# Two similarity layers: the second layer's centred rows summed with float32 matmuls only

### Which function is being tuned?

```python
def conv(x):                       # x: (2, 256, 256, 384) float32
    s = box_sum(x, 2, 5)           # over w
    num = box_sum(s * s, 3, 20)    # over channels
    d = box_sum(box_sum(x * x, 2, 5), 3, 20)
    return nan_to_num(num / (d * norm), nan=1.0)

x = x + conv(gn(x))
x = x + conv(gn(x))
```

### Which lines change?

It takes the cutting away: the two subtractions on VectorE, their two semaphores, the bf16 copy of the band matrix, and the bf16 branch in `rows_summed`. All 64 blocks of layer 1 now make `s_ps` with 8 float32 matmuls, as layer 0 does.

```diff
@@ rows_summed (TensorE)
-                    data = centred[q % 2]
-                    thirds = rows_in_thirds(q)
-                    if thirds:
-                        pe.wait_ge(rows_low_cut, rows_cut_until(q))
...
-                                if thirds:
-                                    parts = (top_half_rows(data[:, :, 0:n])[:, half_row],
-                                             top_half_rows(rows_mid)[:, half_row], rows_low[:, half_row, :])
-                                    band = band_wb[:, j, at:at + WN]
-                                else:
-                                    parts, band = (data[:, half_row, 0:n],), band_w[:, 0, j, at:at + WN]
-                                for i, part in enumerate(parts):
-                                    last = nc.tensor.matmul(s_ps[0:n, into:into + WN], part, band,
...
+                                last = nc.tensor.matmul(s_ps[0:n, into:into + WN],
+                                                        centred[q % 2][:, (2 * b + r) * HALVES + j, 0:n],
+                                                        band_w[:, 0, j, at:at + WN], start=(r == 0 and j == 0),
+                                                        stop=(r == 1 and j == HALVES - 1), skip_group_check=True)
@@ VectorE
-                def cut_rows_mid(q):
-                    k = rows_cut_until(q) - 1
-                    dve.wait_ge(rows_centred, q + 1)
-                    if k >= 1:
-                        dve.wait_ge(s_summed, q - CUT_EVERY + 1)
-                    rows = centred[q % 2][:, :, 0:IN[1]]
-                    nc.vector.tensor_tensor(rows_mid, rows, top_half_rows(rows), ALU.subtract
-                                            ).then_inc(rows_mid_cut, 1)
-
-                def cut_rows_low(q):
-                    dve.wait_ge(rows_mid_cut, rows_cut_until(q))
-                    nc.vector.tensor_tensor(rows_low, rows_mid, top_half_rows(rows_mid), ALU.subtract
-                                            ).then_inc(rows_low_cut, 1)
...
-                        nc.vector.tensor_copy(band_wb[:], band_w[:, 0, :, :])
                         nc.vector.tensor_copy(band_b[:], band_c[:])
                         extra_terms()
                     cut_mid(start)
-                    if layer == 1:
-                        cut_rows_mid(start + 1)
-                        cut_rows_low(start + 1)
...
-                        if q + 2 < end and rows_in_thirds(q + 2):
-                            cut_rows_mid(q + 2)
                         approach(q)
                         refine(q)
-                        if q + 2 < end and rows_in_thirds(q + 2):
-                            cut_rows_low(q + 2)
```

More of the change, by code:

```diff
@@ L45 @@
 RECIPS = 3
-CUT_EVERY = 2
 TINY = 2.0 ** -100
@@ L56, in top_half @@
     return tile.bitcast(BF16).rearrange("p (n two) -> p n two", two=2)[:, :, 1]
-def top_half_rows(rows):
-    return rows.bitcast(BF16).rearrange("p s (c two) -> p s c two", two=2)[:, :, :, 1]
 def similarity_layers_kernel(nc, x, bands_w, bands_c, mix, out):
@@ L118, in similarity_layers_kernel @@
         band_b = sb("band_b", [P, sum(OUT)], BF16)
-        band_wb = sb("band_wb", [P, HALVES, W], BF16)
         identity = sb("identity", [P, P])
@@ L128, in similarity_layers_kernel @@
             "p (j n) -> p j n", j=HALVES) for i in range(2))
[L129 to L132, removed]
         t_ps = ctx.enter_context(nc.psum_tensor("t_ps", [P, 2 * BANK], F32))
@@ L161, in similarity_layers_kernel @@
         rows_squared = sem("rows_squared")
-        rows_mid_cut = sem("rows_mid_cut")
-        rows_low_cut = sem("rows_low_cut")
         t_summed = sem("t_summed")
@@ L184, in place @@
             return q // NBLOCK, tiles[tile_of(visit) % SLOTS][:, e * BSEG:(e + 1) * BSEG, :]
[L186 to L191, removed]
         def landed(tile, n):
@@ L468, in rows_summed @@
                                 into = b * BANK + r * W + at
-                                half_row = (2 * b + r) * HALVES + j
-                                if thirds:
-                                    parts = (top_half_rows(data[:, :, 0:n])[:, half_row],
-                                             top_half_rows(rows_mid)[:, half_row], rows_low[:, half_row, :])
-                                    band = band_wb[:, j, at:at + WN]
-                                else:
-                                    parts, band = (data[:, half_row, 0:n],), band_w[:, 0, j, at:at + WN]
-                                for i, part in enumerate(parts):
-                                    last = nc.tensor.matmul(s_ps[0:n, into:into + WN], part, band,
-                                                            start=(r == 0 and j == 0 and i == 0),
-                                                            stop=(r == 1 and j == HALVES - 1 and i == len(parts) - 1),
-                                                            skip_group_check=True)
+                                last = nc.tensor.matmul(s_ps[0:n, into:into + WN],
+                                                        centred[q % 2][:, (2 * b + r) * HALVES + j, 0:n],
+                                                        band_w[:, 0, j, at:at + WN], start=(r == 0 and j == 0),
+                                                        stop=(r == 1 and j == HALVES - 1), skip_group_check=True)
                     last.then_inc(s_summed, 1)
```

### What did one profiled run look like?

The page is one execution under the profiler, slowest core; times in us unless marked ns, Lnnn a source line. Parts: engine busy times, 40 slices in busy tenths (PEclk is TensorE's granted clock), DMA queues, the critical chain, the costliest instruction groups (busy, mean ns, idle before and its releaser), DMA issues.

```text
span 1078.0 us, 23121 instructions; the slowest of 8 cores (1074.3 to 1078.0 us)
## 1 busy us (share of the span) xinstructions
PE 869.3 (81%) x9498; PEld 854.5 (79%) x9498; DVE 941.4 (87%) x1126; ACT 697.1 (65%) x1176; POOL 827.7 (77%) x388
## 2 busy tenths in 40 slices
PE   0000489999999999999993888988989989899886
PEld 0000389999999999999992888888889888889886
DVE  4888768999999999999997999988998999998996
ACT  0000268888888888888871767766776767767674
POOL 0000169999999999999973888988889888888886
PEclk9999999999999999999996999999999999999998
DMA  9999001444444420000000043233334411111013
GB/s 286 339 339 336 10 2 81 163 162 162 162 162 162 162 82 2 2 2 2 2 2 0 2 162 148 114 143 142 112 151 162 162 82 82 81 82 81 36 48 162
DMA packets 9320, 123.30 MB, mean 114 GB/s; under 512 B 1152, under 2 KB 1408, under 8 KB 2048
## 3 DMA queue, kind: packets, MB, share of 16 engines
q1 hardware_dynamic: 9216, 121.82, 30.4%
HBM read 69.91 MB, written 51.90 MB: 113 GB/s over the span
## 4 chain that ended last, share of the span: by engine, by line
PE 57%; DVE 26%; DMA 9%; issue 4%; ACT 3%; POOL 1%; SPq 0%; POOLq 0%; DVEq 0%; ACTq 0%
PE t_ps L448 17%; PE s_ps L477 16%; PE num_ps L514 16%; DMA tile<-x_dram 9%; DVE extra_addnum L669 8%; PE den_ps L497 8%; DVE extra_addden L664 7%; DVE shared L624 3%; DVE den_ps L617 3%; DVE stats L552 2%; ACT top L346 2%; DVE lane_mv L560 1%; DVE mid L655 0%; SPq L228 0%; PE num_ps L433 0%
## 5 line engine op out<-in xcount | busy, mean ns | idle before, releaser
L274 POOL TENSOR_TENSOR centred<-tile,mean_row 128x1024 f32<-128x1024 f32 (+1 forms) x128 | 295.5, 2309 | 129.4 <-DVE mean_row L569 129.4
L282 POOL TENSOR_TENSOR tile<-tile,shared 128x960 f32<-128x960 f32 (+1 forms) x128 | 272.4, 2128 | 94.0 <-DVE shared L635 94.0
L289 POOL TENSOR_TENSOR low<-mid 128x1024 bf16<-128x1024 f32 (+1 forms) x128 | 272.0, 2125 | 23.3 <-DVE mid L655 23.3
L448 PE MATMUL t_ps<-band_w,square 128*128 128x130 f32 (+1 forms) x2048 | 255.4, 278 | 10.6 <-ACT square L336 6.5
L346 ACT ACTIVATE top<-t_ps,rvar_col 128x512 bf16<-128x512 f32 (+1 forms) x256 | 175.6, 687 | 135.2 <-PE t_ps L448 112.3
L514 PE MATMUL num_ps<-band_c,sT 128*128 128x120 f32 (+1 forms) x2048 | 252.4, 277 | 0.0
L448 PEld LDWEIGHTS t_ps<-band_w,square 128*128 128x128 f32 (+1 forms) x2048 | 242.1, 190 | 11.8 <-DVE mid L655 5.2
L514 PEld LDWEIGHTS num_ps<-band_c,sT 128*128 128x128 f32 (+1 forms) x2048 | 241.6, 194 | 0.0
L477 PE MATMUL s_ps<-band_w,centred 128*128 128x130 f32 (+1 forms) x1536 | 193.2, 278 | 0.0
L552 DVE BATCH_NORM_STATS2 stats<-tile 128x6 f32<-128x384 f32 (+3 forms) x357 | 166.8, 523 | 28.6 <-DMA tile<-x_dram 28.6
L655 DVE SCALAR_TENSOR_TENSOR mid<-t_ps,rvar_col,top 128x1024 f32<-128x1024 f32 (+1 forms) x128 | 163.8, 1279 | 28.0 <-ACT top L346 28.0
(11 more groups left out here) (57 smaller groups left out, 824.2 us busy)
## 6 DMA issues: line engine op xcount, KB each, us to landing
tile<-x_dram SPq DMA_DIRECT2D x23, 2112.0 KB, 30.6
out_dram<-tile SPq DMA_DIRECT2D x15, 2112.0 KB, 7.1
first_layer_out<-tile SPq DMA_DIRECT2D x8, 2112.0 KB, 15.3
tile<-first_layer_out SPq DMA_DIRECT2D x8, 2112.0 KB, 9.0
tile<-x_dram SPq DMA_DIRECT2D x2, 1056.0 KB, 43.7
out_dram<-tile SPq DMA_DIRECT2D x4, 528.0 KB, 2.7
band_w<-bands_w_dram SPq DMA_DIRECT2D x1, 512.0 KB, 42.3
band_c<-bands_c_dram SPq DMA_DIRECT2D x1, 114.0 KB, 34.2
```

The source lines that it names most:

```text
L274: nc.gpsimd.tensor_tensor(centred[q % 2][:, :, 0:n], rows[:, :, 0:n], mean_row[:, 0:n].unsqueeze(1).to_broadcast([P, BSEG, n]), ALU.subtra ...
L282: nc.gpsimd.tensor_tensor(rows[:, :, 0:n], rows[:, :, 0:n], out_view(recip[q % RECIPS], layer).rearrange("p (s c) -> p s c", c=n), ALU.sub ...
L289: nc.gpsimd.tensor_tensor(low[q % 2][0:n, :], mid[q % 2][0:n, :], top_half(mid[q % 2][0:n, :]), ALU.subtract).then_inc(low_cut, 1)
L448: last = nc.tensor.matmul(t_ps[0:n, into:into + WN], square[q % 2][:, (2 * b + r) * HALVES + j, 0:n], band_w[:, 1, j, at:at + WN], start=( ...
```

### How fast was the old version?

| what | value |
|---|---|
| median of 3 runs | 1080.72 us (1080.27 to 1081.88) |
| the profiled execution, its own time | 1079.82 us |
| its span, slowest core | 1078.0 us (cores 1074.3 to 1078.0) |
| TensorE matmul busy | 869.3 us (81%) |
| VectorE busy | 941.4 us (87%) |
| GpSimd busy | 827.7 us (77%) |
| ScalarE busy | 697.1 us (65%) |
| mean granted TensorE clock | 0.975 on that core |

### Did it help?

Change in run time: -5.8%.

| what | before | after |
|---|---|---|
| median | 1080.98 us (1080.27 to 1081.88, 4 runs) | 1018.77 us (1017.75 to 1019.30, 4 runs) |
| ratio after / before | | 0.9423, 95% interval 0.9407 to 0.9439 |
| profiled execution, its own time | 1079.82 us | 1019.30 us |
| span of the slowest core | 1078.0 us | 1017.5 us (cores 1012.8 to 1017.5) |
| layer 1, us a block, from GpSimd's count | 420 x 3 / 168 = 7.50 | 360 x 3 / 166 = 6.51 |

The change takes off 62 us, 5.8%. It is in layer 1: 64 blocks x (7.50 - 6.51) = 63 us. One further run of the kernel before, 1106.12 us with one die at a lower granted clock, counts as slow, and all ratios here are of the others, the fast ones. The stretch of layer 0 holds the same work after as before, and layer 1's stretch, which had TensorE busy 370.65 of 420 us, now has no gap. The columns are those of rows 1.

The account below looks back on a forecast made before the run. The prediction took VectorE's cuts, with its queue order, to bound layer 1. 64 blocks x (7.50 - 6.6) = 58 us off 1080.7, small gains and fill and drain cancelling, gave about 1023 us, between 1016 and 1032.

Parts of the forecast that it names:

- the pace after: Layer 1 after the change: 6.6 us a block, just under layer 0's 6.65, as channel sums are a little smaller.
- TensorE then sets layer 1: Layer 1 after the change: TensorE sets the pace as in layer 0, at 6.6 us a block.
- VectorE's cuts bound layer 1; they hold back the matmuls: Layer 1 before: VectorE's two cuts set 7.50 us a block; bf16 matmuls waited 38.6 us in 420 for the second.
- with the order of its queue: VectorE in layer 1: the cuts also hold back the instructions behind them in its queue; no separate size given.
- Removes 153.0 us of VectorE's 386.8, which unties it: VectorE in layer 1's stretch: removing both cuts leaves 4.2 us a block, so VectorE no longer sets the pace.
- GpSimd needs 6.47 us a block, and less if the removed cuts had slowed it: GpSimd in layer 1: 362.3 us for 56 blocks, close to the 6.6 us pace but staying below it.
- It adds 8 us on TensorE, now on the path: Layer 1 row sums: float32 matmuls 1.80 us against 1.55 for bf16, 0.25 us for each of 32 blocks.
- The way to the other side, 1089 to 1095 us: Rival: TensorE's order, not the cuts, sets the pace; waits move elsewhere, 8 to 14 us are added; slower: 0.03.
- The clock: Layer 1's stretch: the granted clock, 0.98 before, should reach layer 0's 1.00; no time given.

### Why was the prediction right, and where it was wrong?

The main cause: the two subtractions that cut the rows read two SBUF tensors each, and so could not run beside GpSimd. They held GpSimd in a loop of 15.05 us per two blocks (its own 12.1, 0.9 and about 1.0 in which a cut kept it out, about 1.0 of weighing behind the second cut), against 13.06 us that TensorE needs after the change. With work on the same elements that reads one SBUF tensor in their place, and every wait kept, the kernel took 1004.79 us against 1079.44 before. That TensorE's wait for the cuts was not the cost is shown by a kernel that made both cuts and read neither: 1079.87 us. The change drops the cuts, and TensorE, at 6.53 us a block, becomes the limit: 64 x (7.52 - 6.53) = 63 us; 62.2 were measured.

- **Time.** Forecast 1023 us, between 1016 and 1032; measured 1018.77 us. The sum was 64 x (7.50 - 6.6) = 58 us. The term that was mis-sized is the pace after, taken as 6.6 us from layer 0's 6.65; it measured 6.53. 64 x 0.07 = 4.5 us is the whole miss of 4.2. TensorE's four sums of a block (row sums, num, squares' sums, den) took 1.83, 1.77, 1.79 and 1.14 us.
- **"TensorE then sets layer 1."** Right: busy 360.00 of 360 us, at a granted clock of 1.00.
- **"VectorE's cuts bound layer 1; they hold back the matmuls."** The cuts were right, the way they bound was wrong. The 38.6 us that the bf16 matmuls waited for the second cut were a symptom: with that wait taken away and the cuts left in place the kernel took 1079.87 us, ratio 1.0003 (0.9993 to 1.0013). The step that failed was reading the largest wait of TensorE as the loop, when TensorE had slack; what it lost there it lost elsewhere instead. The sum came out all the same, because it took the pace before from a count, 7.50 us a block, which holds whatever causes it. The other half of the step, "with the order of its queue", was right: with the weighing moved ahead of the second cut the kernel took 1044.60 us, 35 less, since GpSimd no longer waited for it behind that cut.
- **"Removes 153.0 us of VectorE's 386.8, which unties it."** VectorE's busy time contained waiting for GpSimd. A cut that started as GpSimd ended took 1.20 us, not 2505 or 2962 ns. VectorE's load alone did not set the pace: in the kernel with the weighing moved, which has the same instructions, VectorE's busy time fell from 13.8 (386.77 / 28) to 11.9 us (310.11 / 26) a round.
- **"GpSimd needs 6.47 us a block, and less if the removed cuts had slowed it."** They had: 334.42 us for 55.3 blocks is 6.04 us. The clause stood there as an aside and was the cause; 7.50 was 6.47 of GpSimd's time plus its 1.03 us of waiting for the weighing.
- **"It adds 8 us on TensorE, now on the path."** More was added: without the cuts, the bf16 matmuls gave 1006.79 us and the float32 ones 1018.77, 10 us by the ratios and 12 by the medians. The step was mis-sized: 24 bf16 matmuls took 1.55 us in the row that the forecast read, behind a wait for a cut, but 1.37 where TensorE ran without a gap, against 1.83 for the float32 ones, not 1.80. The sum did not need this term.
- **The way to the other side, 1089 to 1095 us.** With the float32 sums and all cuts and waits kept the kernel took 1080.82 us, ratio 1.0010 (1.0000 to 1.0019). Longer work on TensorE was absorbed: the first cut behind it began 0.4 us later and took 2.45 us in place of 2.84, as it ended 1.0 us after the same GpSimd instruction either way.
- **The clock.** It went from 0.98 to 1.00 as forecast, and was worth nothing: in the kernel that made both cuts and read neither, the clock was 1.00 from 620 to 1040 us and the time 1079.87 us.

What stays open: how the loop's last two microseconds split exactly between the second cut and the weighing. GpSimd's spans are rough, and the split comes from VectorE's rows and from the 35 us that the reordering gave. That it is the second SBUF input, and not another trait of a cut, rests on the replaced work and on VectorE's other instructions, which write as much beside GpSimd in 1.06 to 1.28 us; no run changed the inputs alone.

### What carries over to other kernels?

When two engines each show an instruction that is longer in some rounds than in others of the same shape, lay their timelines side by side before counting either as load: the busy time may be one engine waiting for the other, and no view of waits names it. Test a large wait of an engine that has slack by asking where the time would go if it were gone; a pace per block, counted from instructions, is the better basis for a sum, since it holds whatever sets it. Giving up a cheaper form on one engine (0.3 to 0.5 us a block on TensorE here) pays when the work that feeds it disturbs two others.

### What did the runs show of the hardware?

- A float32 subtraction on VectorE of 128x960 with both inputs in SBUF took 1.15 us with GpSimd idle (at 760.81 us with cuts in every fourth block), 1.20 when it started as a GpSimd instruction ended, and 2.84 to 2.98 when it started early in one; the GpSimd instruction after it took 2.81 us in place of 1.91. Statistics over the same 960 elements, one SBUF input, took 1.21 us beside GpSimd, and subtractions and products with one operand in PSUM 1.05 us. In the kernel with the weighing first, where the cuts fell later in GpSimd's instructions, they took 1662 and 1814 ns.
- A cut that waits need not get the next turn. With cuts in every fourth block, 19 of the 128 first cuts of the eight cores took about 5.9 us: three GpSimd instructions ran to their end at full pace first, and the cut ended 1.0 us after the last.
- A drop of the clock can hide in such a loop. Before, from 823 to 825 us, the granted clock was 0.50, the 1.2 GHz level, after TensorE had waited 1.58 us for a cut; most rounds have such a wait and no drop (1.00 from 807.6 to 810 us). The 24 row-sum matmuls took 2.71 us there in place of 1.55 (chain of waits), the next first cut came 1.6 us later and took 1.20 us in place of 2.84, and the round after began where it would have, at 844.87, 30.1 us after the first cut of the round before the drop (814.78), two rounds of 15.05.

```profile
822.72 2.71 PE s_ps L477 x24
825.43 2.28 PE num_ps L514 x16
...
844.87 2.84 DVE extra_addden L664
```

- With all 8 cores in dense matmuls, the granted clock stayed at 1.00, the 2.4 GHz level, for the 360 us of layer 1's stretch, on every core.
